# Audio tower: order of the first scores, the third mean, and the output stores changed

## The chip, the cores and the metric

The kernel runs on one core of a Trainium2 chip. Times are microseconds of that core for one execution. The core has five engines that run their own instruction queues in order: TensorE (PE in the profile), VectorE (DVE), ScalarE (ACT), GpSimd (POOL) and SyncE (SP). They wait for one another with semaphores.

## The reference

```python
# x: (64, 64, 375)  batch, feature, time
h = tok(x)                       # windows of 8 time steps (375 padded to 376: 47 windows);
                                 # scores = w . x + b, softmax over the 8, weighted sum of x
h = h + attn(layernorm(h))       # 8 heads, rank 32, over 47 tokens of 64 features
h = h + ffn(layernorm(h))        # gelu hidden 256, 8 experts; the expert with the largest
                                 # gate probability is taken, times that probability
# output: (64, 47, 64)
```

The layer norm has no weights: `(x - mean) / sqrt(var + 1e-5)`.

## The kernel before

Two batch entries share the 128 partitions (2 x 64 features), so there are 32 pairs. They form 16 rounds of two pairs for pooling and 16 steps of two pairs for attention, and four quarters (`q`) of eight pairs for the norms and the feed-forward part.

*Scores and pooling.* `score(g, s)` (L807) multiplies four pairs of chunk `s` of group `g` by the score weights. Group 0 has two chunks (pairs 0 to 7), group 1 has six (pairs 8 to 31); x comes in eight chunks of four pairs. When all scores of a group are there, VectorE makes the window softmax: `window_max(g)` (maximum, plus bias, subtract), ScalarE's `window_exp(g)`, then `window_probs(g)` (L613: total, reciprocal, multiply). For rounds 0 to 7 `early_round(n)` (L827) spreads the weights over the partitions with TensorE, two spreads a round; VectorE multiplies one pair straight from PSUM (`direct`), ScalarE copies the other (`copy_weights`) and GpSimd multiplies it (`product`). From round 8 on the weights go through DRAM (`wrows`) and come back by DMA. `window_sum(n)` (L626) adds the eight products into `hT`.

*Norm of a quarter.* `centre(n)` (L839) subtracts the mean by a matmul with a centring matrix, ScalarE squares it (`spread`, L444), `variance(n)` (L854) is a matmul with the averaging matrix, ScalarE takes logarithm and exponential for the inverse root (`inverse_root`, L452) and VectorE multiplies (`scale`, L651). `exchanged(q)` and `swapped(q)` make the copy with the two halves of the partitions swapped. n = 0 to 3 are the norms ahead of attention, 4 to 7 those ahead of the feed-forward part. For n = 2 and up, VectorE first copies the centred values out of PSUM to `cen` (`centred`, L645), since centre and variance share one bank there.

*Attention step k.* `flip_x(k)`, `make_g(k)` (TensorE) and `evac_g(k)` (ScalarE, two copies to `GX`); `scores(k)`; `max_sub(k)` (VectorE, row maximum and subtraction); `exp(k)` (ScalarE); `row_sum(k)` (VectorE, sum and reciprocal); `normalise(k)` (GpSimd); `transpose_p(k)`, `evac_t(k)`, `context(k)`, `evac_c(k)`, `project(k)`, `residual(k)`.

*Order.* Each engine's order is written out by hand. Steps up to 3 stand as a list (TensorE from L948 on), the others in a loop `for i in range(4, NSTEP + 1)` on every engine (TensorE L1039, ScalarE L531, VectorE L719), where round `i` works on scores(i), transposes and context of i - 3, project(i - 4) and flip and G of i + 1. `MEAN_AT`, `VAR_AT` and `SWAP_AT` say in which round a quarter's centre, variance and exchange stand. `idle_work(n)` (L817) is n filler products of 128x376 without use, so that TensorE isn't idle.

*Output.* The feed-forward part has eight tiles (quarter q, batch half), in which VectorE mixes the experts and writes `osb`; `s_fin` counts the finished tiles 0 to 6, `s_last` the three parts of the last one. The 376 rows (8 pairs x 47) of a tile lie in three blocks of 128 partitions, with an overlap. `PARTS` cuts them into ten stores, none over the end of a 47-row sequence; six of them hold a whole sequence of 47 rows, the others 26, 34, 13 and 21. SyncE issues all ten of a tile, and of the last tile six, with four from ScalarE. SyncE's last instruction is the wait for all stores (L319).

## Time and profile before

| what | value |
|---|---|
| median of 3 runs | 183.85 us (183.85 to 185.02) |
| span of the profiled execution | 184.3 us |
| the same execution, its whole time | 186.16 us |
| TensorE busy | 165.6 us, 90% of the span |
| VectorE busy | 131.6 us, 71% |
| ScalarE busy | 98.1 us, 53% |
| GpSimd busy | 79.2 us, 43% |

Busy time is an average over stages that have different limits, so it says little on what a single stage waits for; the timelines do. A time in brackets at the end of a timeline line is how long the engine stood idle before it, and behind the arrow stands what ended that. Lines of instructions are merged where they follow one another, with their count (x16). "Granted clock" is the share of TensorE's full clock (2.4 GHz) in a stretch: 1.00 or 0.50 for a stretch at one level, in between for one that has both.

### The profile page before, as it was taken

How to read it: one execution, taken by the hardware profiler on the slowest of the kernel's cores; microseconds unless marked ns; L12 is line 12 of the kernel's file. 1: busy time of each engine (PE TensorE's matmuls, PEld its weight loads, DVE VectorE, ACT ScalarE, POOL GpSimd, SP SyncE). 2: the span in 40 equal slices, each digit the busy share in tenths (PEclk: the TensorE clock that was granted, in tenths of full speed). 3: DMA queues.
4: the chain of work that ended last, by engine and by line, in shares of the span. 5: the costliest groups of instructions: out<-in, count | busy, mean ns of one | idle time of the engine just before them, and what ended most of it. 6: DMA issues, size and time to landing. Idle time of an engine off the chain costs nothing.

```text
span 184.3 us, 4763 instructions
## 1 busy us (share of the span) xinstructions
PE 165.6 (90%) x1922; PEld 109.9 (60%) x1922; DVE 131.6 (71%) x241; ACT 98.1 (53%) x170; POOL 79.2 (43%) x75
## 2 busy tenths in 40 slices
PE   7599959869997999999999987999999999999930
PEld 4263232434675678877878676777666657657720
DVE  2423834798989888999688875575759658858970
ACT  2002314475676778797888869662736563552000
POOL 6400632254879846547976823303213030331200
PEclk9978978999999999999999999999999999999995
DMA  1999980026225300000000000000000000000010
GB/s 19 312 354 377 368 124 0 8 87 180 79 84 145 113 4 4 0 4 4 4 0 4 2 4 5 0 4 0 8 17 15 7 20 10 17 20 10 14 24 17
DMA packets 14452, 11.35 MB, mean 62 GB/s; under 512 B 8123, under 2 KB 14427, under 8 KB 14430
## 3 DMA queue, kind: packets, MB, share of 16 engines
q1 hardware_dynamic: 12734, 10.68, 19.8%
q10 hardware_dynamic: 1696, 0.37, 1.0%
q8 instruction: 15, 0.25, 0.6%
q14 instruction: 7, 0.06, 0.1%
HBM read 10.22 MB, written 0.82 MB: 60 GB/s over the span
## 4 chain that ended last, share of the span: by engine, by line
PE 67%; DVE 15%; ACT 5%; issue 5%; DMA 3%; SPq 1%; POOL 1%; DVEq 0%; ACTq 0%
PE bank L1036 15%; PE bank L903 6%; PE bank L926 6%; PE bank L915 5%; DVE hT L630 5%; PE bank L876 4%; PE bank L889 4%; PE bank L820 4%; DMA x_sb<-in_x_dram 3%; PE bank L851 3%; PE bank L940 3%; PE bank L857 3%; DVE ysel L780 3%; DVE x_sb L777 2%; PE bank L1037 2%
## 5 line engine op out<-in xcount | busy, mean ns | idle before, releaser
L412 POOL TENSOR_TENSOR h_fine<-x_sb,h_coarse 128x752 fp32r<-128x752 f32 x8 | 14.4, 1798 | 42.3 <-DVE gate L769 24.0
L358 POOL TENSOR_TENSOR Ex<-Ex,rrec 128x752 f32<-128x752 f32 x16 | 23.2, 1449 | 21.0 <-DVE rrec L681 20.9
L777 DVE TENSOR_TENSOR x_sb<-bank,gate 128x512 f32<-128x512 f32 x24 | 16.6, 690 | 11.0 <-PE bank L1037 10.9
L1036 PE MATMUL bank<-wd_coarse,h_coarse 128*128 128x512 f32 x48 | 22.7, 473 | 0.0
L461 ACT COPY GXall<-bank 128x504 f32<-128x504 f32 x32 | 17.0, 588 | 4.5 <-PE bank L876 4.5
L679 DVE TENSOR_REDUCE rsum<-Ex 128x16 f32<-128x752 f32 x16 | 14.9, 933 | 5.9 <-ACT Ex L466 5.8
L1036 PE MATMUL bank<-wd_coarse,h_fine 128*128 128x512 f32 x48 | 18.9, 395 | 0.0
L1036 PE MATMUL bank<-wd_fine,h_coarse 128*128 128x512 f32 x48 | 18.9, 395 | 0.0
L351 POOL TENSOR_TENSOR prod<-x_sb,wbc 128x376 f32<-128x376 f32 x8 | 7.8, 993 | 21.8 <-ACT wbc L437 20.1
L780 DVE TENSOR_REDUCE ysel<-x_sb 128x64 f32<-128x512 f32 x24 | 16.5, 686 | 0.8
L903 PE MATMUL bank<-ident,Ex 111*128 111x111 f32 x128 | 15.6, 265 | 1.1 <-ACT C L478 1.1
L669 DVE TENSOR_REDUCE rmax<-bank 128x16 f32<-128x752 f32 x16 | 14.7, 916 | 2.2 <-PE bank L889 2.2
L820 PE MATMUL bank<-warm 128*128 128x376 f32 x30 | 15.0, 634 | 1.3 <-DVE warm L579 1.3
L348 POOL TENSOR_TENSOR prod<-x_sb,wb 128x752 f32<-128x752 f32 x8 | 14.4, 1800 | 2.5 <-DMA wb<-wrows 1.3
L671 DVE TENSOR_TENSOR Ex<-bank,rmax 128x752 f32<-128x752 f32 x16 | 15.1, 942 | 0.5
L630 DVE TENSOR_REDUCE hT<-prod 128x94 f32<-128x752 f32 x16 | 14.7, 922 | 0.8 <-POOL prod L351 0.7
L903 PEld LDWEIGHTS bank<-ident,Ex 111*128 111x128 f32 x128 | 12.3, 141 | 4.1 <-issue 2.7
L466 ACT ACTIVATE Ex<-Ex 128x752 f32<-128x752 f32 x16 | 13.5, 843 | 1.6 <-DVE Ex L671 1.6
L926 PEld LDWEIGHTS bank<-C,VOg 128*64 128x64 f32 x256 | 10.9, 135 | 5.4 <-ACT C L478 3.2
L915 PE MATMUL bank<-PT,GXall 64*64 64x94 f32 x512 | 13.6, 242 | 0.6 <-ACT PT L472 0.6
L926 PE MATMUL bank<-C,VOg 128*64 128x94 f32 x256 | 13.9, 249 | 0.0
L876 PE MATMUL bank<-XQ,qk 64*64 64x188 f32 x256 | 13.9, 332 | 0.0
(108 smaller groups left out, 304.7 us busy)
## 6 DMA issues: line engine op xcount, KB each, us to landing
x_sb<-in_x_dram SPq DMA_DIRECT2D x8, 750.0 KB, 11.8
wb<-wrows SPq DMA_DIRECT2D x16, 188.0 KB, 3.5
out_dram<-osb SPq DMA_DIRECT2D x46, 11.8 KB
wd_sb<-in_L_ffn_Wd_dram SPq DMA_DIRECT2D x2, 256.0 KB
k_sb<-in_L_attn_K_dram ACTq DMA_DIRECT2D x2, 64.0 KB, 4.9
VOg<-in_L_attn_VO_dram ACTq DMA_DIRECT2D x4, 32.0 KB, 6.6
w_sb<-in_L_ffn_W_dram SPq DMA_DIRECT2D x2, 64.0 KB
out_dram<-osb SPq DMA_DIRECT2D x8, 6.5 KB
```

The source lines that it names most:

```text
L358: pool.tensor_tensor(v, v, rrec[k % 2][:, :].unsqueeze(2).to_broadcast([P, 16, NW]), ALU.mult).then_inc(s_pn, 1)
L461: nc.scalar.copy(GX[k % 4][:, a * GX_COLS:(a + 1) * GX_COLS], psG[:, a, 0:GX_COLS]).then_inc(s_gev, 1)
L630: nc.vector.tensor_reduce(hT[:, 2 * n:2 * n + 2, :], prod[:, n % 2].rearrange("p j (w k) -> p j w k", k=WIN), AX.X, ALU.add).then_inc(s_po ...
L671: nc.vector.tensor_tensor(Ex[k % 4][:, :, :, :, 0:NW].rearrange("p h g c u -> p h (g c) u"), sS, rmax[:, :].rearrange("p (h g) -> p h g", ...
L777: link(dve, nc.vector.tensor_tensor(z[:, j % 2, :, :], psY[j].rearrange("p (c e) -> p c e", e=E), gate[:, 2 * j + b2, :].unsqueeze(1).to_b ...
L780: nc.vector.tensor_reduce(ysel[:, j, :], z[:, j % 2, :, :], AX.X, ALU.add).then_inc(s_ys, 1)
L820: mm(bank[:, where, 0:T], warm[:, 0:P], warm[:, :], start=True, stop=True)
L876: last = mm(psG[h2 * F:h2 * F + F, a, c2 * G4:(c2 + 1) * G4], qk[a * F:a * F + F, c * P + h2 * F:c * P + h2 * F + F], XQ[a * F:a * F + F, ...
L903: last = nc.tensor.transpose(psT[:, g, y * P:y * P + TOP], Ex[k % 4][0:TOP, h2, g, 2 * cc:2 * cc + 2, :].rearrange("p c u -> p (c u)"), id ...
L915: last = mm(psC[h2 * F:h2 * F + F, cp, i * 2 * NW:(i + 1) * 2 * NW], GX[k % 4][cp * F:cp * F + F, x0:x0 + F], PT[k % 2][cp * F:cp * F + F, ...
L926: last = mm(psO(k)[b2 * F:b2 * F + F, :], VOg[:, cp, cc, :], C[k % 2][:, cp, b2, :, cc, :], start=(cp + cc == 0), stop=(cp + cc == 2))
L1036: mm(psY[j], h[t % 2][:, c, t0:t0 + P], w[:, c, :], start=(c == 0 and i == 0), stop=False)
```

## The change

1. On TensorE, the two fillers behind score(1, 0) go; early rounds 2 and 3 each stand one score earlier; score(1, 5), which stood behind variance(0), now stands ahead of centre(0), with three fillers ahead of it. Early rounds 4 and 5 stand ahead of flip_x(0), and 6 and 7 ahead of scores(0).
2. `window_probs` is split: the total becomes `window_total`. Maximum, exponential and total of group 1 stand ahead of scale(0) and inverse_root(0), reciprocal and multiply behind scale(0). ScalarE's copies and VectorE's sums 4 and maximum 0 change places to fit. scale(1) stands ahead of max_sub(2).
3. The third mean: centre(2) stands behind scores(5), no longer ahead of context(2); variance(2) and the inverse root move from round 5 to round 6, the root ahead of exp(5) and scale(2) behind row_sum(5) and ahead of max_sub(6). The copy to `cen` is made by ScalarE.
4. Stores: seven a tile in place of ten. Three of them take two neighbouring sequences at once (94 partitions). Of tile 6, ScalarE issues every other one; of the last tile, per block, SyncE 1, 2, 1 and ScalarE 1, 1, 1.

```diff
-        STORES = 16 * 10
+        STORES = 16 * 7
-        MEAN_AT = {5: 2, 9: 3, 12: 4, 14: 5}
-        VAR_AT = {5: 2, 9: 3, 12: 4, 14: 5}
+        MEAN_AT = {9: 3, 12: 4, 14: 5}
+        VAR_AT = {9: 3, 12: 4, 14: 5}
...
-        PARTS = [(0, 0, 0, NW), (1, 3, 0, NW), (2, 5, 2 * P - 5 * NW, NW),
-                 (0, 2, 0, P - 2 * NW), (1, 4, 0, NW), (2, 7, 0, NW),
-                 (0, 1, 0, NW), (1, 2, P - 2 * NW, NW), (2, 6, 0, NW), (1, 5, 0, 2 * P - 5 * NW)]
+        PARTS = [(0, 0, 2, 0, NW), (1, 3, 2, 0, NW), (2, 6, 2, 0, NW), (0, 2, 1, 0, P - 2 * NW),
+                 (1, 2, 1, P - 2 * NW, NW), (1, 5, 1, 0, 2 * P - 5 * NW), (2, 5, 1, 2 * P - 5 * NW, NW)]
...
+            r0 = q * QP + r
+            if rows > 1:
+                src = osb[t % 2][p0:p0 + rows * NW, j, :]
+                eng.dma_start(o[b2, r0:r0 + rows, :, :], src).then_inc(s_out[t % 2], 16)
...
             for t in range(NT - 1):
                 sp.wait_ge(s_fin, t + 1)
-                for p in PARTS:
+                for p in PARTS[0::2] if t == NT - 2 else PARTS:
                     store(sp, t, *p)
...
# ScalarE
             def spread(n):
-                if n < 2:
+                if n < 3:
                     act.wait_ge(s_mean, n + 1)
                     nc.scalar.activation(sq[:, :], psLN(n), ACT.Square).then_inc(s_sq, 1)
+                    if n == 2:
+                        nc.scalar.copy(cen[:, :], psLN(n)).then_inc(s_cen, 1)
...
             spread(0)
+            window_exp(1)
             inverse_root(0)
             swapped(0)
-            window_exp(1)
-            evac_g(0)
             copy_weights(4)
             copy_weights(5)
-            evac_g(1)
+            evac_g(0)
             copy_weights(6)
             copy_weights(7)
+            evac_g(1)
...
             for i in range(4, NSTEP + 1):
+                if i == 6:
+                    spread(2)
                 if live(i - 3):
                     evac_t(i - 3)
+                if i == 6:
+                    inverse_root(2)
                 if live(i - 1):
                     exp(i - 1)
...
                 if q == NQ - 1:
+                    act.wait_ge(s_fin, NT - 1)
+                    for p in PARTS[1::2]:
+                        store(act, NT - 2, *p)
...
# VectorE
+            def window_total(g):
+                dve.wait_ge(s_wexp, g + 1)
+                nc.vector.tensor_reduce(wsum[:, :], wexp[:, g, :].rearrange(win, k=WIN), AX.X, ALU.add).then_inc(s_wsum, 1)
...
             window_sum(3)
+            window_max(1)
+            window_total(1)
             scale(0)
-            window_max(1)
             window_probs(1)
             direct(4)
             direct(5)
+            window_sum(4)
             max_sub(0)
-            window_sum(4)
...
             row_sum(0)
+            scale(1)
             max_sub(2)
-            scale(1)
...
                 if live(i - 1):
                     row_sum(i - 1)
-                if i == 5:
-                    centred(2)
+                if i == 6:
+                    scale(2)
...
# TensorE
             score(1, 0)
-            idle_work(2)
             pe.wait_ge(s_sel, 4)
             early_round(0)
             early_round(1)
             score(1, 1)
+            early_round(2)
             score(1, 2)
-            early_round(2)
+            early_round(3)
             score(1, 3)
-            early_round(3)
+            idle_work(1)
             score(1, 4)
+            idle_work(2)
+            score(1, 5)
             pe.wait_ge(s_vset, 14)
             centre(0)
             idle_work(1, 2)
             pe.wait_ge(s_qkc, 1)
             variance(0)
-            score(1, 5)
-            idle_work(1, 2)
+            idle_work(2, 2)
             exchanged(0)
-            idle_work(1, 2)
+            early_round(4)
+            early_round(5)
             pe.wait_ge(s_pset, 7)
             flip_x(0)
             make_g(0)
-            early_round(4)
-            early_round(5)
+            early_round(6)
+            early_round(7)
             pe.wait_ge(s_wsub, 2)
             scores(0)
             flip_x(1)
             make_g(1)
-            early_round(6)
-            early_round(7)
...
                     transpose_p(i - 3)
-                if i in MEAN_AT and i > 5:
+                if i == 6:
+                    variance(2)
+                if i in MEAN_AT:
                     centre(MEAN_AT[i])
                 if live(i + 1):
                     flip_x(i + 1)
                     make_g(i + 1)
-                if i == 5:
-                    centre(2)
...
                 if live(i):
                     scores(i)
+                if i == 5:
+                    centre(2)
```

## Rows read from the trace of the kernel before

**Rows 1.** The page's part 4: shares of the chain that ended last.
```profile
PE 67%; DVE 15%; ACT 5%; issue 5%; DMA 3%; SPq 1%; POOL 1%; DVEq 0%; ACTq 0%
```

**Rows 2.** Timeline, TensorE, 0 to 50 us: start, length, what [idle before, releaser].
```profile
15.84 1.53 PE L820 MATMUL bank<-warm 128*128 128x376 f32 x4
17.30 0.91 PE L825 MATMUL bank<-wexp,sel 32*128 32x376 f32 x8
...
24.92 1.25 PE L851 MATMUL bank<-hT,center 128*128 128x376 f32 x2 [2.10 <-DVE hT L630]
...
27.21 1.46 PE L857 MATMUL bank<-sq,mean 128*128 128x376 f32 x2
28.60 0.85 PE L812 MATMUL bank<-x_sb,wscore 128*32 128x376 f32 x8
...
41.37 0.44 PE L867 MATMUL bank<-ident,XQ 128*128 128x128 f32 x2 [1.15 <-ACT GXall L461]
...
48.26 0.87 PE L889 MATMUL bank<-GXall,XQ 64*64 64x188 f32 x16
```

**Rows 3.** Timeline, VectorE, 0 to 50 us.
```profile
15.51 0.55 DVE L619 TENSOR_TENSOR wexp<-wexp,wrec 128x376 f32<-128x376 f32 x1
...
29.86 0.55 DVE L662 TENSOR_TENSOR XQ<-bank,rstd 128x376 f32<-128x376 f32 x1 [5.09 <-ACT rstd L455]
...
32.38 0.55 DVE L617 TENSOR_REDUCE wsum<-wexp 128x47 f32<-128x376 f32 x1 [0.59 <-ACT wexp L432]
...
33.45 0.55 DVE L619 TENSOR_TENSOR wexp<-wexp,wrec 128x376 f32<-128x376 f32 x1
...
46.08 0.94 DVE L669 TENSOR_REDUCE rmax<-bank 128x16 f32<-128x752 f32 x1 [0.37 <-PE bank L889]
```

**Rows 4.** The loads of x: issue lengths and starts, landing times.
```profile
L270 SPq DMA_DIRECT2D x_sb<-in_x_dram x8: 503/1553/2902, 2.0 to 11.1; - x8
...
DMA to landing us min/median/max: 6.4/11.8/12.6
```

**Rows 5.** Stretches: length, busy time and instructions, granted clock, DMA share, GB/s.
```profile
25.50:26.00 0.50, 0.50 (x3) 0.21 (x2) 0.00 (x0) 0.00 (x0) 0.00 (x0) 0.50 0.99 211
```

**Rows 6.** Timeline, TensorE, 50 to 70 us.
```profile
59.42 0.90 PE L851 MATMUL bank<-hT,center 128*128 128x376 f32 x2 [1.02 <-DVE hT L630]
...
66.55 0.90 PE L837 MATMUL bank<-XQ,exchange 128*128 128x376 f32 x2
...
68.17 0.98 PE L903 MATMUL bank<-ident,Ex 111*128 111x111 f32 x8
```

**Rows 7.** Timeline, ScalarE, 0 to 66 us.
```profile
33.32 1.06 ACT L461 COPY GXall<-bank 128x504 f32<-128x504 f32 x2 [0.97 <-PE bank L876]
...
63.12 0.60 ACT L454 ACTIVATE sq<-bank,eps 128x376 f32<-128x376 f32 x1
63.75 0.52 ACT L455 ACTIVATE rstd<-sq 128x376 f32<-128x376 f32 x1
...
64.89 0.84 ACT L466 ACTIVATE Ex<-Ex 128x752 f32<-128x752 f32 x1
```

**Rows 8.** Timeline, VectorE, 50 to 74 us.
```profile
65.77 0.94 DVE L679 TENSOR_REDUCE rsum<-Ex 128x16 f32<-128x752 f32 x1 [0.52 <-ACT Ex L466]
```

**Rows 9.** Timeline, SyncE's queue, 173 us to the end.
```profile
174.06 7.25 SPq L260 DMA_DIRECT2D out_dram<-osb  x16
```

**Rows 10.** Timeline, VectorE, 158 to 185 us.
```profile
178.54 0.22 DVE L783 TENSOR_TENSOR osb<-ysel,bank 128x64 f32<-128x64 f32 x1
```

**Rows 11.** Waits of SyncE's queue: line, waited for, us, times, longest.
```profile
SPq L319 <- DMA out_dram<-osb: 2.6, 1, 2.6
SPq L298 <- DMA wrows<-wexp: 1.2, 1, 1.2
```

**Rows 12.** The stores to wrows: issue length min/median/max, first and last start.
```profile
L288 SPq DMA_DIRECT2D wrows<-wexp x4: 582/601/719, 34.0 to 36.1; - x4
```

**Rows 13.** A stretch of 1 us near the end, columns as in rows 5.
```profile
179.00:180.00 1.00, 0.00 (x0) 0.00 (x0) 0.00 (x0) 0.00 (x0) 0.00 (x0) 0.50 0.08 18
```

More of the change, by code:

```diff
@@ L249, in g_cols, with store @@
             return v[:, :, 0:GW].rearrange("p a (c y) -> p a c y", c=2)[:, :, :, 0:NW]
-        PARTS = [(0, 0, 0, NW), (1, 3, 0, NW), (2, 5, 2 * P - 5 * NW, NW),
-                 (0, 2, 0, P - 2 * NW), (1, 4, 0, NW), (2, 7, 0, NW),
-                 (0, 1, 0, NW), (1, 2, P - 2 * NW, NW), (2, 6, 0, NW), (1, 5, 0, 2 * P - 5 * NW)]
+        PARTS = [(0, 0, 2, 0, NW), (1, 3, 2, 0, NW), (2, 6, 2, 0, NW), (0, 2, 1, 0, P - 2 * NW),
+                 (1, 2, 1, P - 2 * NW, NW), (1, 5, 1, 0, 2 * P - 5 * NW), (2, 5, 1, 2 * P - 5 * NW, NW)]
         o = out.rearrange("(r b) t c -> b r t c", b=2)
-        def store(eng, t, j, r, lo, hi):
+        def store(eng, t, j, r, rows, lo, hi):
             q, b2 = t // 2, t % 2
             p0 = r * NW + lo - STARTS[j]
-            eng.dma_start(o[b2, q * QP + r, lo:hi, :], osb[t % 2][p0:p0 + hi - lo, j, :]).then_inc(s_out[t % 2], 16)
+            r0 = q * QP + r
+            if rows > 1:
+                src = osb[t % 2][p0:p0 + rows * NW, j, :]
+                eng.dma_start(o[b2, r0:r0 + rows, :, :], src).then_inc(s_out[t % 2], 16)
+            else:
+                eng.dma_start(o[b2, r0, lo:hi, :], osb[t % 2][p0:p0 + hi - lo, j, :]).then_inc(s_out[t % 2], 16)
         block = ctx.enter_context(nc.Block())
@@ L611, in window_max @@
                     op1=ALU.subtract).then_inc(s_wsub, 1)
+            def window_total(g):
+                dve.wait_ge(s_wexp, g + 1)
+                nc.vector.tensor_reduce(wsum[:, :], wexp[:, g, :].rearrange(win, k=WIN), AX.X, ALU.add).then_inc(s_wsum, 1)
             def window_probs(g):
                 n = g + 1
-                dve.wait_ge(s_wexp, n)
                 v = wexp[:, g, :].rearrange(win, k=WIN)
-                link(dve, nc.vector.tensor_reduce(wsum[:, :], v, AX.X, ALU.add), s_wsum, n)
+                dve.wait_ge(s_wsum, n)
                 link(dve, nc.vector.reciprocal(wrec[:, :], wsum[:, :]), s_wrec, n)
@@ L688, in _ @@
             window_max(0)
+            window_total(0)
             window_probs(0)
@@ L855, in variance @@
                 pe.wait_ge(s_sq, n + 1)
+                after(pe, s_cen, n - 1)
                 after(pe, s_ln, n)
@@ L1041, in _ @@
                     transpose_p(i - 3)
-                if i in MEAN_AT and i > 5:
+                if i == 6:
+                    variance(2)
+                if i in MEAN_AT:
                     centre(MEAN_AT[i])
```

## Prediction

> **What bounds the kernel now.** I read the page first. TensorE is busy 90% of the span (table above) and holds 67% of the chain that ended last, VectorE 15% [rows 1]. So I walked the queues in order of time and asked of every TensorE gap what ended it. The span falls into three parts. From 8 to about 50 us TensorE is mostly not the limit: it waits for VectorE, for ScalarE and for its own half clock. From 50 to 166 us it is packed, apart from one wait of about 1 us for `centre(2)` [rows 6] and a stretch at 103 to 114 us that moves along with what is ahead of it. From 166 us on VectorE works without a gap, and its last instruction ends at 178.76 [rows 10]. The span ends at 184.3, so 5.5 us of it belong to the output stores alone. A microsecond won ahead of 50 us reaches the end in full, if nothing in the middle takes it back; one won in the last 5.5 us counts in full anyway.
>
> **Part 1, the first scores.** Before, two fillers from 15.84 on, 0.73 each, hold `early_round(0)` to 17.30 [rows 2], although the weights it spreads are ready at 15.51 + 0.55 = 16.06 [rows 3]. The change drops the two fillers, so it starts near 16.1: 1.2 us earlier. The four window sums follow in the same steps (each waits for a product and takes 0.94), so the fourth ends near 23.5 instead of 24.8. `centre(0)` can't use all of that, for TensorE's queue now holds, one after the other (a score takes about 0.8, as the last one does at 28.60 [rows 2], a round of spreads alone 0.83): early 0 and 1 (16.1 to 16.95), score(1,1) to 17.7, early 2 to 18.5, score(1,2) to 19.3, early 3 to 20.15, score(1,3) to 20.9, one filler 0.73, score(1,4) to 22.4, two fillers 1.46, score(1,5) from 23.85 to 24.6. `centre(0)` thus begins at 24.6, 0.3 earlier than at 24.92 [rows 2]. score(1,5) needs the last chunk of x. The last issue starts at 11.1 and the longest landing is 12.6, so it is there by 23.7 at the latest [rows 4]: no wait.
>
> The larger gain is the clock. Before, TensorE stood idle for 2.1 us ahead of `centre(0)`, and the granted clock was 0.50, the 1.2 GHz level, around it [rows 2, 5]: `centre(0)` took 1.25 and `variance(0)` 1.46, where such a pair takes 0.90 at the full 2.4 GHz. Without the gap: centre 24.6 to 25.5, square to 26.0, variance 26.1 to 27.0, logarithm and exponential (0.60 + 0.52 [rows 7], with starts between) to 28.15. `scale(0)` begins at 28.15 instead of 29.86 [rows 3].
>
> Beside it, window softmax 2 runs in VectorE's idle 5.09 us [rows 3]: maximum and subtraction took 30.41 to 31.79 and now run 24.7 to 26.1, the exponential to 26.7, the total to 27.3. Behind `scale(0)` (0.55) only reciprocal and multiply stay, 34.00 - 32.93 = 1.07 [rows 3]: weights ready at 29.7 instead of 34.0.
>
> **Part 2, from there to the loop.** These 4.3 us don't arrive whole, for TensorE still goes through a chain with ScalarE. exchanged(0) is at 28.75, early 4 and 5 at 29.7, flip_x(0) and make_g(0) at 30.55, ScalarE's copy `evac_g(0)` 31.8 to 32.85 (0.9 behind make_g's start, 1.06 long [rows 7]), scores(0) at 32.9, then scores and copies alternate in their old steps: flip_x(3), at 41.37 before [rows 2], comes at 39.2, and centre(1) at 40.4. The sum it needs ends at 39.3. So 2.2 us are left. variance(1) ends at 42.95, `scale(1)` runs 44.15 to 44.7, and it is now ahead of `max_sub(2)` in VectorE's queue, which therefore starts at 44.65 instead of 46.08 [rows 3]: the moved scale makes the maximum wait about 1 us for the root that it didn't wait for before. scores(3) comes at 46.6 instead of 48.26 [rows 2], and the loop starts 1.45 us early.
>
> **Part 3, third mean behind its scores.** Before, `centre(2)` stands ahead of context(2) and waits 1.02 us for window sum 11 [rows 6]. Now context(2) and scores(5) fill that place: 1.0 us less. The copy to `cen` moves from VectorE to ScalarE, which has room at that point. But the root moves to round 6, and a chain hangs behind it. In time of the forecast, round 6 starts at 59.85; transposes to 60.65; variance(2) to 61.55; logarithm and exponential to 62.7; then exp(5) 0.84 [rows 7] to 63.5, because it is queued behind them; row sum 0.94 [rows 8] and a reciprocal, a quarter of a microsecond, to 64.7; `scale(2)` 0.55 to 65.2. `exchanged(2)` waits for that. TensorE's own work ahead of it (flip, G, context, scores: 1.0 + 0.65 + 0.75) is done at 63.95, so it stands 1.3 us. exchanged(2) comes at 65.25 instead of 66.55 [rows 6]. The wait removed comes back one round later; the front is worth 1.3 us from here on. Behind it queue project(2) and round 7's transposes (68.17 before [rows 6], 66.87 then), and for exchanged(2) waits ScalarE's swap copy and its evac_g(7). If VectorE's and ScalarE's cover were better than I think, 1.3 more would stay; if the chain is a microsecond worse, 0.3 is left.
>
> **Part 4, the stores.** SP issues 16 stores (ten of tile 6, six of tile 7) from 174.06 in 7.25 us, to 181.31, then waits 2.6 for the last to land, 183.9 [rows 9, 11], and 0.4 close the span. Is it the issue or the transfer? From 179 to 180 the DMA share is 0.08 at 18 GB/s while nothing else is moved [rows 13]; one engine of sixteen is 0.0625. So the transfers run on little more than one DMA engine and are backed up. 20 stores are 2 x 376 rows of 256 B = 192 KB; at 18 to 22 GB/s they need 8.8 to 10.7 us from about 175 on, which is the end seen. A share above 0.0625 says that some shapes (34, 13, 21, 26 rows) do use several engines, so shape decides. The change sends three pairs of 94 rows per tile in place of six stores of 47. What a 94-row store costs no row shows. Bounds: one engine, as the 47-row ones, and sixteen, as the x loads. I take "more than one", since most lengths here do; then the backlog is gone before the last store is issued, and the exact number hardly matters.
>
> The Trainium skill (DMA: Bandwidth & Descriptors, "Why a DMA increments its semaphore by 16 and not by 1") says that a store uses the largest number of engines up to 16 that divides the slowest dimension of both sides: 47 gives one, and 94 against 2 gives two. The share above agrees with the first half. By that rule the sum is the one I take. The same page ("Issuing engines are not separate DMA queues") says that a second issuing engine saves only issue time, which speaks against any gain from the ScalarE half beyond 0.45 us per store.
>
> With an empty queue the last store is issued when VectorE ends (178.76 - 1.3 = 177.46). For landing, the four stores to `wrows` serve: the last issue starts at 36.1, takes about 0.6, and SP waits 1.2 more [rows 11, 12]: 1.8 us; with 47 rows at 14 ns (18 GB/s, 256 B) 2.45. End 179.95, with the closing 0.4 180.3. The tail shrinks from 5.5 to 2.8: 2.7 us. Bounds: 0 if backed up, 3.3 if it lands like the small store.
>
> **Sum.** 1.3 + 2.7 = 4.0 us of the profiled span of 184.3, which is 0.45 above the runs' median of 183.85. The same difference from the median: 179.9 us.
>
> **Rivals.**
> (a) *Pairs on one engine.* As many rows as before on one engine: the backlog starts 1.3 earlier and ends 1.3 earlier, 182.55. For it: the 47-row stores do just that. Against: the other shapes don't. 0.12.
> (b) *The front gives nothing.* The chain root, exp(5), row sum, scale at round 6 is a microsecond longer, or the evac chain at 33 to 40 us eats more: only the tail is left, about 181.1. For it: ScalarE and VectorE are the engines waited for there. 0.14.
> (c) *No wait at exchanged(2).* The removed 1.0 stays, and 1.3 of stall goes: 178.6. Against it stands the queue order itself. 0.10.
> (d) *Slower.* The new stops (1.3 us at exchanged(2), about 1.2 at scores(1) and flip_x(3)) let the granted clock fall to 0.50 as the 2.1 us stop did [rows 2, 5]. In the packed loop a round takes 4 to 4.8 us at full clock (59.42 to 68.17 is about two), so at half clock it costs up to 4 more. A little over one such round uses up the 4.0 gained, two end near 188. Against: the 1.02 us stop [rows 6] had no such effect, and these are nearer to it than to 2.1. 0.05.
> The forecast as it stands, within 1 us: 0.55. The rest, 0.04, is something unseen, mostly still faster.
>
> **Range and chances.** About 1% is what can be told from no change here, so faster is below 182.0. Forecast, (b), (c) and most of the rest are faster: 0.82; (a) is within 1%: 0.13 with the rest; (d): 0.05. The range runs from (c) to just under (a), 178.4 to 182.4, and leaves (a), (d) and a little more out.
>
> **What would show it.** Right: granted clock 1.00 from 16 to 30 us; scale(0) at 28.2 and the weights of window group 2 at 29.7; scores(3) at 46.6; no wait ahead of centre(2), one of about 1.3 us ahead of exchanged(2); round 7's transposes at 66.9; VectorE's end at 177.5; SP's last wait over within 2.5 us of it. Wrong: a clock of 0.50 behind 30 us, a wait of TensorE elsewhere in the loop, or stores still landing 4 us behind VectorE's end.

## Result, and the profile after

| | before | after |
|---|---|---|
| median, us | 185.64 (183.81 to 187.26, 20 executions) | 183.26 (183.05 to 183.89, 20 executions) |
| span of the profiled execution, us | 184.3 | 181.5 |
| its whole time, us | 186.16 | 183.30 |
| VectorE's last instruction ends, us | 178.76 | 178.75 |
| behind it to the end of the span, us | 5.54 | 2.75 |

The ratio is 0.9899, interval 0.987 to 0.9929: 1% faster. Forecast were 179.9 us and a range of 178.4 to 182.4; the measured time lies outside it, 3.4 us above the forecast. The table already says where: the tail shrank by 2.8 us (forecast 2.7), and VectorE ends where it ended before, although it should have ended 1.3 earlier. Executions more than 1.5% above the quickest of the same kernel, at a lower granted clock, count as slow: here and below they stand in the medians and ranges, but not in the ratios.

The chain that ended last, from the page of the changed kernel, answers to [rows 1]:

```profile
PE 65%; DVE 9%; ACT 8%; DMA 8%; SPq 6%; issue 3%; ACTq 0%; DVEq 0%
```

VectorE's share fell from 15% to 9%, and DMA and SyncE's queue have 14% together instead of 4%: more of the chain now leads over loads.

TensorE's timeline of the changed kernel, 8 to 72 us (start, length, in brackets the idle time before and its releaser), answers to [rows 2, 6]:

```profile
15.99 0.91 PE L845 MATMUL bank<-wexp,sel 32*128 32x376 f32 x8 [1.66 <-DVE wexp L637]
...
24.87 0.84 PE L832 MATMUL bank<-x_sb,wscore 128*32 128x376 f32 x8 [0.94 <-DMA x_sb<-in_x_dram]
25.64 0.90 PE L871 MATMUL bank<-hT,center 128*128 128x376 f32 x2
...
29.87 0.90 PE L857 MATMUL bank<-XQ,exchange 128*128 128x376 f32 x2 [0.53 <-DVE XQ L680]
...
40.60 0.44 PE L888 MATMUL bank<-ident,XQ 128*128 128x128 f32 x2 [1.15 <-ACT GXall L469]
...
41.76 0.90 PE L871 MATMUL bank<-hT,center 128*128 128x376 f32 x2
...
47.98 0.87 PE L910 MATMUL bank<-GXall,XQ 64*64 64x188 f32 x16 [0.69 <-DVE Ex L689]
...
59.49 0.90 PE L871 MATMUL bank<-hT,center 128*128 128x376 f32 x2
...
61.12 0.98 PE L924 MATMUL bank<-ident,Ex 111*128 111x111 f32 x8
...
66.35 0.90 PE L857 MATMUL bank<-XQ,exchange 128*128 128x376 f32 x2 [1.29 <-DVE XQ L680]
...
67.98 0.98 PE L924 MATMUL bank<-ident,Ex 111*128 111x111 f32 x8
```

Against the forecast: the first spreads at 15.99 (16.1) are right. TensorE had reached score(1,5), the L832 line at 24.87, at 23.93 (forecast 23.85), but there it **waited 0.94 us for the last chunk of x**, where "no wait" was forecast, and started at 24.87. centre(0) follows at 25.64 (24.6), variance(0) at 27.20, exchanged(0) at 29.87, flip_x(0) at 31.75, flip_x(3) at 40.60 (39.2), centre(1) at 41.76 (40.4), scores(3) at 47.98 (46.6). In the loop centre(2) at 59.49 has no wait, round 6 starts at 61.12 (59.85), and the stop ahead of exchanged(2) is 1.29 us (forecast 1.3), which then runs at 66.35 (65.25). Round 7's transposes stand at 67.98, before at 68.17: 0.2 us won where 1.3 was forecast. From the first scores on everything is 1.0 to 1.4 us behind the forecast, and the distance hardly changes.

The loads of x, same kernel, answer to [rows 4]:

```profile
L274 SPq DMA_DIRECT2D x_sb<-in_x_dram x8: 498/1592/2872, 2.0 to 11.2; - x8
...
DMA to landing us min/median/max: 6.4/11.8/13.7
```

The last issue starts at 11.2 and the longest landing is 13.7, which makes 24.9: that chunk is there at the moment at which score(1,5) starts, 24.87.

VectorE's timeline of the changed kernel, 10 to 72 us, answers to [rows 3, 8]:

```profile
25.77 0.55 DVE L621 TENSOR_REDUCE wmax<-bank 128x47 f32<-128x376 f32 x1 [2.44 <-PE bank L832]
...
29.26 0.55 DVE L680 TENSOR_TENSOR XQ<-bank,rstd 128x376 f32<-128x376 f32 x1 [0.89 <-ACT rstd L463]
...
30.20 0.55 DVE L637 TENSOR_TENSOR wexp<-wexp,wrec 128x376 f32<-128x376 f32 x1
...
45.46 0.55 DVE L680 TENSOR_TENSOR XQ<-bank,rstd 128x376 f32<-128x376 f32 x1 [1.58 <-ACT rstd L463]
45.93 0.93 DVE L687 TENSOR_REDUCE rmax<-bank 128x16 f32<-128x752 f32 x1
...
64.67 0.94 DVE L697 TENSOR_REDUCE rsum<-Ex 128x16 f32<-128x752 f32 x1 [1.52 <-ACT Ex L474]
...
65.81 0.49 DVE L680 TENSOR_TENSOR XQ<-cen,rstd 128x376 f32<-128x376 f32 x1
```

The maximum of window group 2 at 25.77, scale(0) at 29.26 (28.15), the weights multiplied at 30.20, ready 1.05 later than the forecast's 29.7. At 45.46 scale(1) waits 1.58 us for the root, with the maximum at 45.93 queued behind it. At 64.67 the row sum of step 5 waits for the exponential, and scale(2) at 65.81 is what exchanged(2) waited for.

The end of the changed kernel: SyncE's queue from 177.86 on, its wait, and two stretches (length, busy time and instructions of the five columns, granted clock, DMA share, GB/s); they answer to [rows 9, 11, 13]:

```profile
177.86 0.46 SPq L264 DMA_DIRECT2D out_dram<-osb  x1
178.77 0.61 SPq L262 DMA_DIRECT2D out_dram<-osb  x1
```
```profile
SPq L324 <- DMA out_dram<-osb: 1.6, 1, 1.6
```
```profile
176.00:177.00 1.00, 0.65 (x3) 0.10 (x1) 0.93 (x3) 0.00 (x0) 0.00 (x0) 1.00 0.25 48
177.00:178.00 1.00, 0.00 (x0) 0.00 (x0) 0.96 (x3) 0.00 (x0) 0.00 (x0) 1.00 0.16 35
```

The last store is issued at 178.77, right behind VectorE's last instruction, and the queue waits 1.6 us for it. While stores are issued the DMA share is 0.16 to 0.25 at 35 to 48 GB/s, before it stood at 0.08 and 18 GB/s for microseconds [rows 13].

### The profile page after: what moved, and what is told of

Same layout as the page of the kernel before. It is cut to its first block, busy times and chain, and to the rows that moved or that the text cites. A ratio compares the mean times of both kernels' runs of the same rounds, so it can differ in the third digit from the quotient of the medians.

```text
span 181.5 us, 4742 instructions
## 1 busy us (share of the span) xinstructions
PE 163.7 (90%) x1924; PEld 109.6 (60%) x1924; DVE 130.9 (72%) x240; ACT 98.6 (54%) x171; POOL 79.4 (44%) x75
## 4 chain that ended last, share of the span: by engine, by line
PE 65%; DVE 9%; ACT 8%; DMA 8%; SPq 6%; issue 3%; ACTq 0%; DVEq 0%
PE bank L1057 15%; DMA x_sb<-in_x_dram 8%; PE bank L897 7%; PE bank L924 6%; PE bank L947 6%; PE bank L936 6%; PE bank L910 5%; SPq L274 5%; ACT GXall L469 3%; PE bank L961 3%; PE bank L878 3%; PE bank L871 3%; DVE ysel L800 3%; PE bank L888 3%; DVE x_sb L797 3%
## 5 line engine op out<-in xcount | busy, mean ns | idle before, releaser
L363 POOL TENSOR_TENSOR Ex<-Ex,rrec 128x752 f32<-128x752 f32 x16 | 23.4, 1461 | 23.0 <-DVE rrec L699 22.8
L797 DVE TENSOR_TENSOR x_sb<-bank,gate 128x512 f32<-128x512 f32 x24 | 16.6, 690 | 11.1 <-PE bank L1058 10.9
L1057 PE MATMUL bank<-wd_coarse,h_coarse 128*128 128x512 f32 x48 | 22.7, 474 | 0.0
L910 PE MATMUL bank<-GXall,XQ 64*64 64x188 f32 x256 | 13.3, 321 | 2.2 <-ACT GXall L469 1.5
L840 PE MATMUL bank<-warm 128*128 128x376 f32 x32 | 14.0, 570 | 1.3 <-DVE warm L594 1.3
L474 ACT ACTIVATE Ex<-Ex 128x752 f32<-128x752 f32 x16 | 13.4, 840 | 2.3 <-DVE Ex L689 2.3
```

The lines of the kernel that those rows point to most:

```text
L363: pool.tensor_tensor(v, v, rrec[k % 2][:, :].unsqueeze(2).to_broadcast([P, 16, NW]), ALU.mult).then_inc(s_pn, 1)
L797: link(dve, nc.vector.tensor_tensor(z[:, j % 2, :, :], psY[j].rearrange("p (c e) -> p c e", e=E), gate[:, 2 * j + b2, :].unsqueeze(1).to_b ...
L910: last = mm(psS[half * F:half * F + F, h2, b2 * G4:(b2 + 1) * G4], XQ[h2 * F:h2 * F + F, q, r0 + r, b2 ^ h2, :], g_cols(GX[k % 4], h2, b2, ...
L1057: mm(psY[j], h[t % 2][:, c, t0:t0 + P], w[:, c, :], start=(c == 0 and i == 0), stop=False)
```

## Experiments

Each ratio is against the kernel before, timed on the same chip; times are medians with lowest, highest and number of executions. Where only four to six were timed, the spread of the kernel before makes the interval wide. Diffs are against the changed kernel unless "before" is said. Line numbers differ a little from kernel to kernel. "Cold" stands for a stretch at the granted clock of 0.50.

### Where the two microseconds of the sum's base went

**The kernel before, once more** (no edit).

> The kernel before, unchanged, for a second trace. Theory A (clock): the profiled execution of before took 186.16 us and held 5.5 us at the half clock (12 to 15 and 25 to 29 us); other executions took 183.85. If those differ by the clock, an execution of about 183.9 has a span near 182.0, centre(0) and variance(0) at 0.9 us each, and TensorE's round 7 starts near 66 us instead of 68.2. Theory B (the difference lies outside the span): the span is 184 us in both.

185.52 us (183.82 to 187.25, 10), ratio 1.0036 [0.9981, 1.009].

**The stores alone**, on the kernel before:

```diff
+ PARTS, store(), STORES, and the two issuing loops of the change; all else as before
```

> Before with part 4 alone (pairs, two queues). Theory A (the stores' 2.8 us are independent of the front): the time from VectorE's last instruction to the end falls from 5.5 to about 2.75 us, and fast executions fall from 183.9 to about 181.1, which is below the changed kernel, because the old front at full clock is the better one. Theory B (the front was worth nothing either way): as the changed kernel, about 183.2.

181.09 us (181.06 to 183.4, 4), ratio 0.9843 [0.9759, 0.9928]. Granted clock in stretches of the two kernels, first the kernel before in its second measurement, then the stores alone:

```profile
12.00:15.00 3.00, 3.00 (x12) 1.10 (x4) 1.40 (x3) 0.47 (x2) 0.00 (x0) 0.59 1.07 378
...
25.00:28.00 3.00, 3.00 (x5) 1.72 (x6) 0.00 (x0) 0.48 (x1) 0.84 (x1) 0.50 0.32 68
```
```profile
12.00:15.00 3.00, 3.00 (x18) 1.31 (x15) 2.01 (x5) 0.99 (x2) 0.00 (x0) 1.00 1.06 378
...
25.00:28.00 3.00, 2.97 (x14) 0.75 (x12) 0.34 (x1) 1.54 (x3) 1.28 (x2) 1.00 0.35 73
```

The kernel before ran at half clock for most of two stretches, the one with the stores alone at 1.00 in both. TensorE's timeline of the latter:

```profile
24.06 0.87 PE L858 MATMUL bank<-hT,center 128*128 128x376 f32 x2 [1.66 <-DVE hT L637]
...
65.94 0.98 PE L910 MATMUL bank<-ident,Ex 111*128 111x111 f32 x8
```

centre(0) starts at 24.06 and round 7 at 65.94, against 24.92 and 68.17 [rows 2, 6]: 2.23 us, with nothing changed ahead of the first output store. So **the same front differs by 2.2 us with the clock that it gets**. The span of 179.3 with the old tail in place of the new (5.54 for 2.8) is 182.0, which is the span of those executions of the kernel before that took 183.82 and 183.84. The profiled execution of the kernel before was a cold one, 2.3 us longer. No trace of it at 183.85 was taken; the two runs together carry this. The executions of the kernel before that were timed beside the experiments fit: those at 183.8 to 184.0 us had a mean granted clock of 0.985 to 0.993 over the whole execution, those at 185.9 to 186.5 one of 0.966 to 0.978, and those above 187 one of 0.960 to 0.962.

**The stores alone, once more**, to see whether they or chance made it quick:

> The stores alone on the kernel before, once more. Theory A: the spread of before, 2.8 us lower: 181.06 at full clock, up to 184.6 with half clock in the front. Theory B (the first three at 181.06 to 181.09 were an exception): all executions near the changed kernel's 183.3.

182.78 us (181.78 to 186.92, 6), ratio 0.9888 [0.9817, 0.996]. Its profile has the clock of 0.50 at 12 to 15 and at 28 to 30 and round 7 at 69.34. A wide spread is there, as in the kernel before; the highest value is above what was expected, and so is the lowest: 181.78 at a mean granted clock of 1.00, where the first measurement had 181.06 and 181.09 at the same clock. So the clock isn't all of the spread; what the other 0.7 us are stays open.

**The front and the third mean without the stores:**

```diff
- the change's PARTS, store(), STORES and issuing loops
+ those of before
```

> The changed kernel with the ten old stores from one queue (parts 1 to 3 alone). Theory A: the front waits for the last chunk of x and is slower than the old front at full clock: about 186.0, 2.8 above the changed kernel, with few slow-clock executions. Theory B: the front is neutral: 183.9 to 184.2 with the stores' cost partly hidden.

185.84 us (185.65 to 185.97, 8), ratio 1.0075 [1.0049, 1.0101]; round 7 at 67.97. By themselves parts 1 to 3 win nothing; by the ratio they cost 0.8%. What they do is take the spread away: all executions lie within 0.4 us, where those of before spread over 3.4.

### The front

**centre(0) ahead of the last score:**

```diff
             score(1, 4)
-            idle_work(2)
-            score(1, 5)
+            idle_work(1)
             pe.wait_ge(s_vset, 14)
             centre(0)
             idle_work(1, 2)
+            score(1, 5)
             pe.wait_ge(s_qkc, 1)
# ScalarE: window_exp(1) behind inverse_root(0); VectorE: window_total(1) behind scale(0)
```

> The changed kernel with centre(0) one filler behind score(1,4) and score(1,5) behind centre(0), the root ahead of the window exponential on ScalarE and scale(0) ahead of the total on VectorE. Theory A (the last chunk of x, landing near 24.8, holds centre(0) through TensorE's queue order): centre(0) starts near 23.4 instead of 25.64, scale(0) near 27.7 instead of 29.26, and 1.0 to 1.5 us are won: about 182.0. Theory B (something behind the front sets the pace whatever the first norm does): no change, 183.2.

182.96 us (182.43 to 187.14, 4), ratio 0.982 [0.9741, 0.9899]. centre(0) comes at 24.23, 1.4 earlier, though 23.4 was expected. But of 1.0 to 1.5 us only 0.1 to 0.8 arrive. The profiled execution took 187.14, 4 us more than the other three, so what it shows explains that one alone. Its timeline, all engines, 23 to 40 us, and a stretch behind:

```profile
27.15 2.14 DVE L622 TENSOR_SCALAR wmaxb<-wmax,tokb 128x47 f32<-128x47 f32 x1
...
27.18 2.07 POOL L367 CAST wd_coarse<-wd_sb 128x512 fp32r<-128x512 f32 x2 [4.37 <-DMA wd_sb<-in_L_ffn_Wd_dram]
...
30.44 0.90 PE L857 MATMUL bank<-XQ,exchange 128*128 128x376 f32 x2 [1.86 <-DVE XQ L680]
```
```profile
32.00:38.00 6.00, 5.82 (x42) 2.66 (x46) 2.07 (x4) 2.28 (x6) 1.93 (x2) 0.50 0.08 26
```

A tiny instruction of VectorE, 0.25 us elsewhere, took 2.14 us beside GpSimd's cast; scale(0), queued behind it, came at 29.85, TensorE stood 1.86 us ahead of exchanged(0), and then ran 32 to 38 us at 0.50. What kept the other three from the full gain isn't seen.

**Other loads out of the way of x**, wd's only once x has landed:

```diff
+            sp.wait_ge(s_x[NX - 1], 16)
             for c in range(HCH):
                 sp.dma_start(wd_sb
```

> The changed kernel with SyncE's two loads of Wd held back until the last chunk of x has landed. Theory A (these loads, of 256-byte rows, share the DMA engines with the last chunk of x from 22 us on and delay it): the last chunk lands near 22.8 instead of 24.8, score(1,5) isn't waited for, centre(0) starts near 24.6 and up to 1 us is won: 182.3. Theory B (the last chunk lands near 24.8 by its own bytes): no change, 183.2.

183.77 us (183.49 to 183.94, 10), ratio 0.9931 [0.9897, 0.9964]. The last chunk landed at 24.55, only 0.3 earlier, so the loads of wd don't hold it up. Two stretches just ahead of that show what is left to do there:

```profile
23.50:24.00 0.50, 0.50 (x3) 0.19 (x1) 0.26 (x1) 0.00 (x0) 0.00 (x0) 1.00 0.06 9
24.00:24.50 0.50, 0.35 (x2) 0.00 (x0) 0.00 (x0) 0.00 (x0) 0.00 (x0) 1.00 0.07 17
```

A share of 0.06 to 0.07 is about one DMA engine of sixteen: fifteen have as good as finished, and the chunk hangs on the last one. What may hold that one up is told below, where part 1 is gone through. The run is half a microsecond slower than the changed kernel, since the later cast meets a larger operation. Timeline, all engines, 24 to 34 us:

```profile
28.68 2.07 POOL L368 CAST wd_coarse<-wd_sb 128x512 fp32r<-128x512 f32 x2 [6.18 <-DMA wd_sb<-in_L_ffn_Wd_dram]
...
29.93 1.05 DVE L638 TENSOR_TENSOR wexp<-wexp,wrec 128x376 f32<-128x376 f32 x1
```

The multiply took 1.05 us, 0.55 elsewhere, and the spreads wait for it.

**scale(1) behind max_sub(2)**, as before:

```diff
-            scale(1)
             max_sub(2)
+            scale(1)
```

> The changed kernel with scale(1) back behind max_sub(2) on VectorE. Theory A (max_sub(2) now waits 1.58 us behind scale(1) for a root it doesn't need): max_sub(2) starts near 45.1 instead of 45.93, and about 0.7 us are won: 182.5. Theory B (the norm of quarter 1 is what the loop waits for): scale(1) becomes late, no gain or up to 0.5 lost.

182.52 us (182.25 to 182.93, 4), ratio 0.9801 [0.9723, 0.9879]; round 7 at 67.61. About 0.7 us of the median come back, of the 1 us that the forecast had seen the maximum wait for the root.

### The third mean

**Back in its old place:**

```diff
-        MEAN_AT = {9: 3, 12: 4, 14: 5}          (VAR_AT alike)
+        MEAN_AT = {5: 2, 9: 3, 12: 4, 14: 5}
# centre(2) ahead of context(2), variance(2) and root in round 5, copy to cen by VectorE
```

> The changed kernel with part 3 undone (centre(2) ahead of context(2) in round 5, variance and root in round 5, copy on VectorE). Theory A (the wait of 1.0 removed came back as the 1.29 at exchanged(2)): within 0.3 us of the changed kernel, with a wait of about 1 us ahead of centre(2) and none ahead of exchanged(2). Theory B (part 3 does save its 1 us and something else takes it): 1 us slower than the changed kernel.

183.24 us (182.85 to 183.71, 9), ratio 0.9911 [0.9874, 0.9948]: the changed kernel's 183.26. TensorE's timeline:

```profile
59.13 0.90 PE L864 MATMUL bank<-hT,center 128*128 128x376 f32 x2 [1.02 <-DVE hT L641]
...
66.26 0.90 PE L850 MATMUL bank<-XQ,exchange 128*128 128x376 f32 x2
```

The wait of 1.02 is back at centre(2), none is left at exchanged(2), and round 7 comes at 67.89 against 67.98. Part 3 moves a stop and is worth nothing.

**exp(5) ahead of the root:**

```diff
-                if i == 6:
-                    inverse_root(2)
                 if live(i - 1):
                     exp(i - 1)
+                if i == 6:
+                    inverse_root(2)
```

> The changed kernel with exp(5) ahead of the inverse root of quarter 2 on ScalarE. Theory A (the 1.29 us stop at exchanged(2) is the queue order: root, exp(5), row sum, scale in a line): exp(5) and the root's wait overlap, the stop falls to about 0.1 and 1.1 us are won: 182.1. Theory B (the stop is set by the root itself): exp(5) ahead delays the root by 0.8, so the stop stays or grows: 183.2 to 184.0.

182.51 us (181.97 to 184.85, 4), ratio 0.9795 [0.9717, 0.9874]. TensorE's timeline:

```profile
61.67 0.98 PE L924 MATMUL bank<-ident,Ex 111*128 111x111 f32 x8
...
65.65 0.90 PE L857 MATMUL bank<-XQ,exchange 128*128 128x376 f32 x2
...
67.28 0.98 PE L924 MATMUL bank<-ident,Ex 111*128 111x111 f32 x8
```

exchanged(2) doesn't wait, and round 6 takes 5.61 us (61.67 to 67.28) instead of 6.86: in the trace 1.25 us, in the medians 0.75 (the profiled execution had started cold and came to round 6 0.55 later than the changed kernel's). This is what the removed 1.0 us wait was worth; the change's order on ScalarE gave it back.

### The stores

**Pairs, SyncE alone issues tile 6:**

```diff
-                for p in PARTS[0::2] if t == NT - 2 else PARTS:
+                for p in PARTS:
                     store(sp, t, *p)
# ScalarE: no stores of tile NT - 2
```

> The changed kernel with all seven stores of tile 6 issued by SyncE (the last tile still from both queues). Theory A (the stores of 47 rows back up one DMA engine, the pairs spread over two, the second queue adds little): the time from VectorE's last instruction to the end grows by at most 0.6 us over the 2.75 of the change, for SyncE has 3.5 us of issue from 173.9 on and is free again near 177.5: 183.3 to 183.8. Theory B (the issue queue is what counted): 1.5 to 2 us more, 185.

183.85 us (183.56 to 184.3, 10), ratio 0.9945 [0.9904, 0.9986]. VectorE ends at 178.69, the last issue starts at 179.25 instead of 178.77, the wait is 1.6 again. The second queue is worth 0.6 us.

**Ten single stores, two queues:**

```diff
-        STORES = 16 * 7      (and the PARTS and store() of pairs)
+        STORES = 16 * 10     (those of before; tile 6 split over two queues)
```

> The changed kernel with the ten old stores a tile, those of tile 6 issued from both queues. Theory A (one DMA engine is the limit): the end stays where the old stores put it, 5.2 to 5.7 us behind VectorE's last instruction, about 185.8. Theory B (the issue is the limit): two queues halve it and the end comes near the changed kernel's, 183.3 to 183.8.

186.14 us (185.82 to 186.63, 10), ratio 1.0072 [1.0037, 1.0106]. VectorE ends at 178.46, the span at 184.1. SyncE's wait and a stretch:

```profile
SPq L320 <- DMA out_dram<-osb: 3.3, 1, 3.3
```
```profile
179.00:180.00 1.00, 0.00 (x0) 0.00 (x0) 0.00 (x0) 0.00 (x0) 0.00 (x0) 0.99 0.08 18
```

The trickle of before, 0.08 and 18 GB/s, is back, and the tail is 5.6 us long. So it is the pairs that empty the queue: 2.9 us between this run and the changed kernel.

### Fillers in the kernel before

**Two fillers ahead of centre(0)**, on the kernel before:

```diff
             score(1, 4)
+            idle_work(2)
             pe.wait_ge(s_vset, 14)
             centre(0)
```

> The kernel before with two fillers between score(1,4) and centre(0), nothing else. Theory A (the idle stretch of 1.7 to 2.1 us there lets the clock fall): the executions near 186 to 187 us go away; what is left lies between 183.8 and 185.1, according to the clock ahead of 18 us alone; the profile shows 1.00 from 23 to 30 us. Theory B (the clock falls by its own timing): the same spread as before, 183.8 to 187.5.

185.31 us (184.44 to 186.82, 12), ratio 1.0024 [0.9978, 1.0071]. A miss: the spread didn't go, it moved up at its low end. Two views of the profiled execution, first the timeline of all engines, 26 to 35 us, then stretches:

```profile
27.46 2.07 POOL L362 CAST wd_coarse<-wd_sb 128x512 fp32r<-128x512 f32 x2 [4.59 <-DMA wd_sb<-in_L_ffn_Wd_dram]
...
28.70 0.88 DVE L607 TENSOR_SCALAR wmaxb<-wmax,tokb 128x47 f32<-128x47 f32 x1
...
32.47 1.31 PE L825 MATMUL bank<-wexp,sel 32*128 32x376 f32 x8 [1.40 <-DVE wexp L619]
```
```profile
25.00:28.00 3.00, 2.97 (x14) 0.75 (x12) 0.35 (x1) 1.54 (x3) 0.54 (x1) 1.00 0.34 71
31.00:32.00 1.00, 0.08 (x4) 0.00 (x0) 0.93 (x3) 0.89 (x2) 0.00 (x0) 1.00 0.00 0
34.00:35.00 1.00, 1.00 (x16) 0.51 (x11) 0.59 (x2) 0.47 (x2) 0.76 (x1) 0.50 0.05 14
```

The clock holds at 1.00 where it had been half before. But the small VectorE instruction meets the cast again (0.88 us), TensorE is busy 0.08 of the stretch 31 to 32, waits 1.40 ahead of the spreads, and the clock then falls there. The fillers moved the place of the fall.

### Versions that beat both kernels

**Old front, new stores, third mean with exp(5) ahead of the root**, and **the same with the two fillers** of the last experiment, the latter measured twice:

> The stores of the change and its third mean with exp(5) ahead of the root, but the front of the kernel before. Theory A (the front is the only part that costs, the mean pays once exp(5) is ahead): 0.9 to 1.0 us below the stores alone (181.1), so 180.1 at full clock, with a second level some 2.3 us higher where the clock is at half in the front. Theory B (what the mean saves is lost later in any order): 181.1.

182.4 us (180.58 to 183.61, 4), ratio 0.9767 [0.9675, 0.9859]; the profiled one was cold from 23 to 30 us.

> The kernel of the old front, the new stores and the third mean with exp(5) ahead, and two fillers between score(1,4) and centre(0), where TensorE stood idle for 1.7 us. Theory A (the clock falls in the front because of that idle stretch): the clock is 1.00 from 18 us on in every profile, the slow executions of the version without the fillers (182.3 to 183.6) go away but for a half clock ahead of 18 us, which costs under 1 us: 180.5 to 181.3. Theory B (the fall comes whatever TensorE does there): two levels as before, 180.6 and 182.4.

182.2 us (181.07 to 182.36, 5), ratio 0.9845 [0.9773, 0.9917].

> The old front with two fillers, the new stores and the third mean with exp(5) ahead of the root, once more. Theory A: between 180.1 and 182.4, never above, and on the median at least 0.8 us below the changed kernel (183.3).

181.13 us (180.78 to 182.76, 6), ratio 0.9825 [0.9756, 0.9894]. Of eleven executions six lie at 180.8 to 181.2 and five at 182.2 to 182.8. Both profiled ones belong to the first (round 7 at 65.86 and 65.83), so what the others lost isn't seen; that stays open.

**The changed kernel with both small repairs**, exp(5) ahead of the root and scale(1) behind max_sub(2):

> The changed kernel with exp(5) ahead of the root of quarter 2 and scale(1) behind max_sub(2). Theory A (the two stops are independent, 0.9 and 0.7 us by the runs that undid one each): they add up, 181.6 to 181.8. Theory B (one covers the other): no better than exp(5) first alone, 182.4.

181.2 us (180.99 to 181.82, 6), ratio 0.9807 [0.9753, 0.9862]. VectorE's timeline:

```profile
45.11 0.94 DVE L687 TENSOR_REDUCE rmax<-bank 128x16 f32<-128x752 f32 x1 [1.26 <-PE bank L910]
```

The maximum of step 2 starts at 45.11 instead of 45.93 (0.8 us), exchanged(2) runs at 64.30 without a wait, round 7 at 65.93: the 1.25 and the 0.8 add up to the 2.05 seen there. The median is 0.4 us below the range that was expected from the two single ones. This is the best version by time and spread together: as quick as the stores alone at full clock, and with the changed kernel's narrow spread. Its profiled execution shows what keeps that spread narrow, in a stretch and in TensorE's timeline:

```profile
12.00:15.00 3.00, 3.00 (x12) 1.13 (x4) 1.41 (x3) 0.36 (x1) 0.00 (x0) 0.57 1.07 378
```
```profile
24.82 0.84 PE L832 MATMUL bank<-x_sb,wscore 128*32 128x376 f32 x8
```

It was cold at 12 to 15 us, so TensorE came to score(1,5) at 24.82, 0.9 later than the 23.93 of the changed kernel's profile, which was warm there. But that one stood waiting for x until 24.87. The wait swallows what such a cold start costs. It doesn't swallow a longer one: in the traces of the two single repairs, colder still at the start, score(1,5) began at 25.25 and 25.41.

## Why the prediction missed, step by step

**What bounds the kernel: right.** The split into three parts held, and a microsecond at round 7 was one at the end (with both repairs 2.05 at round 7, 2.06 in the medians).

**Part 1: the step that failed first** is "The last issue starts at 11.1 and the longest landing is 12.6, so it is there by 23.7 at the latest [rows 4]: no wait". 12.6 came from one execution of a kernel in which nothing waited for the last chunk: there score(1,5) stood at 28.60 [rows 2]. The second trace of the same kernel has 13.5. Over the eighteen profiles of this study the longest landing is 12.5 or 12.6 in nine and 13.4 to 13.7 in nine, with either front; the six in which score(1,5) waited (0.25 to 0.94 us) are all of the second kind, and in no trace does it start before 24.60. The sum had a margin of 0.15 us between 23.7 and 23.85, and centre(0), which needs nothing of that chunk, stood behind it in the queue.

The traces also show what the two kinds differ in. A load of x lands in sixteen parts. Fifteen parts of the last chunk are there by 23.8 in every trace. The sixteenth lands at 23.61 to 23.77 in nine traces, in time for the forecast's 23.85, and at 24.55 to 24.82 in the other nine. In those nine, and in no other, a packet of 16 KB of the instruction queue, 1.05 to 1.13 us long, starts at 21.6 to 22.5 us, while x is still coming; in the other nine it starts at 22.97 or later. The DMA queues of the changed kernel, 21.5 to 22.7 us (queue, kind: packets, MB, share of sixteen engines):

```profile
q8 instruction: 1, 0.02, 5.8%
```

The kernel before has no such line in that stretch. 5.8% of sixteen engines over 1.2 us is one engine for 1.1 us, about what the sixteenth part is late. So in these traces **one DMA engine is taken up by instructions for a microsecond while x still comes in**. That the late part hangs on this engine is inferred, and no run moved the packet. In the ten traces with the changed front it starts within 0.2 us of score(1,4), in the eight with the old front anywhere from 22.45 to 26.45: the change may itself have brought it onto the last chunk, which stays untested.

Against the forecast the step cost 1.0 us at centre(0) (25.64, 24.6) and 1.1 at round 7 (67.98, 66.87). Against the old front at full clock, in the run with the stores alone, the whole changed front is later by more: centre(0) by 1.6 (25.64, 24.06), scale(0) by 1.6 (29.26, 27.66), scores(3) by 1.95 (47.98, 46.03), round 7 by 2.04. Only 0.94 of that is the wait. The rest is the new order, and even the forecast's 24.6 lies behind 24.06. In return the weights of group 2 come 1.0 earlier (multiply at 30.20, 31.24), which doesn't reach flip_x(0): 31.75 against 29.87. Moving the centre back ahead brought less than this.

The clock part was right as a mechanism: 1.00 from 25 us on, centre(0) and variance(0) in 0.90 and 0.87. But it was counted as a gain over the runs, and the old front has it too when it runs warm, as the stores alone did.

**Part 2: right in its steps, 1.4 us late throughout** (flip_x(3), centre(1), scores(3)), 1.1 of them from part 1 and 0.3 of its own; the 1 us that scale(1) costs the maximum was foreseen, and 0.7 to 0.8 came back when it was undone.

**Part 3: right to 0.01 us** in the stop (1.29, 1.3) and its cause. Its judgement, that the removed wait comes back a round later, is what the old place showed (183.24 against 183.26). It named exp(5) as queued behind the root; putting it ahead was worth 0.75 to 1.25.

**Part 4: right**, 2.8 for 2.7. From the start of the last issue to the landing it took 0.6 + 1.6 = 2.2 us where 1.8 to 2.45 was worked out, and the queue was empty when VectorE ended. Ten single stores over two queues kept the tail at 5.6, pairs on one queue gave 3.3 (span 182.0, VectorE 178.69). The Trainium skill (DMA: Bandwidth & Descriptors, "Why a DMA increments its semaphore by 16 and not by 1") puts a 47-row store on one engine and 94 rows against 2 on two; by that rule, the traces agree: 18 GB/s at 0.08 in the one case, 35 to 48 at 0.16 to 0.25 in the other. The Trainium skill (same page, "Issuing engines are not separate DMA queues") says that a second issuing engine saves issue time only. The runs agree: it was worth 0.6 us, about one pair's issue of 0.61.

A small loss, seen in the trace and not tried: tile 7's first multiply starts 0.43 us behind the last instruction ahead of it (173.50, 173.93), before 0.27 (173.68, 173.95). What it waits for isn't shown.

**The sum: the second step that failed** is "The same difference from the median". The sentence ahead of it sets the span of one execution (184.3) beside the whole time of others (183.85), although that execution's own whole time was 186.16. 4.0 was worked out from this execution, 6.8 us of whose front ran at half clock, and then taken off 183.85, the time of executions with less of that. The forecast span of 180.3 and the 1.86 outside it give 182.16, and that belonged on the page. The miss of 3.36 is 2.3 of base and 1.2 of span (181.5 for 180.3), less rounding. With the right base the forecast would have been 182.2, and a median of 185.64 over 20 executions shows that three at 183.85 to 185.02 were a lucky draw.

**The rivals.** (b), the front gives nothing, is the outcome, by another cause than the one named: not a longer chain at round 6 but a load ahead of the first centre, and it was given a chance of 0.14. (a) and (c) fell: the pairs didn't run on one engine, and there is a wait at exchanged(2). (d) didn't come: behind the stops of the changed kernel (1.29 at exchanged(2), 1.15 at flip_x(3)) the clock stayed at 1.00, and 20 executions lie within 0.84 us. Two experiments did show it, on a small scale, behind stops of 1.86 and 1.40 us.

## What to carry to other kernels

Make the sum against the whole time of the execution whose rows you add, and ask what that execution's clock was before you take a difference off any other time. One trace's landing time of a transfer is no safe bound: here one part in sixteen came a microsecond later in half of the traces. Don't put work that feeds the critical chain behind a queue entry that hangs on it, unless the margin is larger than the landings vary. And when a root moves, look at what stands behind it on its engine: here two swaps of one line each were worth 2 us, where the stores were worth 2.8.

## What the runs showed of the hardware

- One and the same kernel, the one before, took 183.8 to 187.6 us, the longer the lower its mean granted clock (0.985 to 0.993 at the one end, 0.960 to 0.962 at the other). In its traces TensorE's clock stood at 0.50 for two stretches of the first thirty microseconds. Behind 20 us such stretches followed TensorE stops of 1.40, 1.68, 1.86, 2.10 and 2.11 us. But two stops of 1.66 us were followed by 1.00, one ahead of 15.99 in the changed kernel and one ahead of 24.06 with the stores alone. The latter stands at the same place in the same order of work as the stop of 1.68 us (old front, third mean with exp(5) ahead). So the length of a stop alone doesn't tell.
- Small instructions of VectorE stretched while GpSimd cast a weight tile: 2.14 us and 0.88 for one of 0.25, 1.05 for one of 0.55, and each ended just behind a cast. The Trainium skill (SBUF — State Buffer, "Who interferes with whom") says that tensor_scalar in a two-port mode, and any VectorE operation with two SBUF inputs beside a GpSimd instruction that reads SBUF, waits for the whole of the other's instruction if it comes second. By that rule, two of these rows agree: L638, with two SBUF inputs, took 1.05 us, and L607, a tensor_scalar, 0.88; whether it ran in a two-port mode no row shows. L622, also a tensor_scalar, took 2.14 us, as long as both casts together (2.07) and not one.
- A 16 KB packet of the instruction queue keeps one DMA engine of sixteen for 1.05 to 1.13 us. In the nine traces in which it fell at 21.6 to 22.5 us, one part of the last load of x landed at 24.55 to 24.82, in the nine others at 23.61 to 23.77.
- A pair of 94 rows of 256 B is issued in 0.61 us, and the last one is in place 1.6 us after its issue ends, though it holds twice the rows of a single store.
